# A state-space block with a quantised FFN: operands shifted by three elements and a new order in four engine lists

## What was changed

`hy` (the scan's result, gated in place) and `g_row` (ln_g) now start three elements into a wider buffer, so that each row of them starts 12 bytes later than before, relative to the buffers they are combined with. The lists of all four engines are in a new order, and what used to open the list of a step (the end of the previous batch's convolution, silu(z) of the first chunks, the first output tiles) now partly closes the list of the step before, or the other way round. Operations and their waits stay as they were.

```diff
@@ -97,7 +97,8 @@
         b_mask = sb("b_mask", [P, 2])
         cw = sb("cw", [P, NCH, TAPS])
         cb = sb("cb", [P, NCH])
-        g_row = sb("g_row", [P, DM])
+        g_rows = sb("g_rows", [P, DM + TAPS])
+        g_row = g_rows[:, TAPS - 1:TAPS - 1 + DM]
         bias_hi = sb("bias_hi", [P, DM], F32R)
         bias_rows = sb("bias_rows", [P, DM], F32R)
         decay = sb("decay", [P, 1])
@@ -125,7 +126,8 @@
         tap0 = sb("tap0", [P, 2, SEQ])
         xc = sb("xc", [P, NCH, SEQ])
         sz = sb("sz", [P, SEQ])
-        hy = sb("hy", [P, NCH, SEQ])
+        hy_rows = sb("hy_rows", [P, NCH, SEQ + TAPS])
+        hy = hy_rows[:, :, TAPS - 1:TAPS - 1 + SEQ]
         y_hi = sb("y_hi", [P, NCH, SEQ], F32R)
         y_lo = sb("y_lo", [P, NCH, SEQ], F32R)
         s_hi = sb("s_hi", [P, SEQ], F32R)
@@ -499,20 +501,19 @@
 
             def step(s):
                 prev, here, nxt = s - 1, s, s + 1
-                conv_tap0(here, 2)
-                conv_tap0(here, 3)
-                gate(here, 1)
+                rstd_2(prev, 0)
                 rstd_1(nxt, 0)
+                rstd_1(nxt, 1)
                 gate(here, 2)
-                rstd_1(nxt, 1)
-                rstd_2(prev, 0)
-                dequantise(here, 0)
-                gate(here, 3)
                 scale_g(prev, 0)
-                dequantise(here, 1)
                 if first(nxt):
                     prepare_b()
                     prepare_bias()
+                if first(nxt):
+                    w_out_low()
+                dequantise(here, 0)
+                gate(here, 3)
+                dequantise(here, 1)
                 y_low(here, 0)
                 y_low(here, 1)
                 y_low(here, 2)
@@ -520,9 +521,10 @@
                 conv_tap0(nxt, 0)
                 scale_g(prev, 1)
                 conv_tap0(nxt, 1)
-                if first(nxt):
-                    w_out_low()
                 gate(nxt, 0)
+                conv_tap0(nxt, 2)
+                gate(nxt, 1)
+                conv_tap0(nxt, 3)
 
             every_step(pool, step)
             rstd_2_pair(0)
@@ -695,44 +697,44 @@
 
             def step(s):
                 prev, here, nxt = s - 1, s, s + 1
-                silu_z(here, 0)
-                taps(here, 3)
-                silu_x(here, 1)
-                silu_z(here, 1)
-                silu_x(here, 2)
-                silu_x(here, 3)
-                squares(prev, 0)
-                silu_z(here, 2)
-                s_high(here)
                 normalise(nxt, 0)
-                silu_z(here, 3)
-                normalise(nxt, 1)
                 if first(nxt):
                     w_in_high(0)
-                norm_2(prev, 0)
+                normalise(nxt, 1)
+                silu_z(here, 3)
                 xn_high(nxt, 0)
-                xn_high(nxt, 1)
-                y_high(here, 0)
-                y_high(here, 1)
-                xd_high(here, 0)
-                if first(nxt):
-                    w_in_high(1)
-                y_high(here, 2)
                 if first(nxt):
                     b_exponential()
                     mask_b()
+                xn_high(nxt, 1)
+                y_high(here, 0)
+                if first(nxt):
+                    w_ffn_high()
+                y_high(here, 1)
+                xd_high(here, 0)
+                y_high(here, 2)
+                if first(nxt):
+                    w_in_high(1)
+                y_high(here, 3)
                 xd_high(here, 1)
-                y_high(here, 3)
+                if first(nxt):
+                    w_x_and_out_high()
                 taps(nxt, 0)
                 squares(prev, 1)
-                if first(nxt):
-                    w_x_and_out_high()
                 taps(nxt, 1)
-                if first(nxt):
-                    w_ffn_high()
                 norm_2(prev, 1)
+                taps(nxt, 2)
                 silu_x(nxt, 0)
-                taps(nxt, 2)
+                silu_z(nxt, 0)
+                silu_x(nxt, 1)
+                taps(nxt, 3)
+                silu_z(nxt, 1)
+                squares(here, 0)
+                silu_x(nxt, 2)
+                silu_x(nxt, 3)
+                silu_z(nxt, 2)
+                s_high(nxt)
+                norm_2(here, 0)
 
             every_step(act, step)
             squares_pair(0)
@@ -869,50 +871,50 @@
 
             def step(s):
                 prev, here, nxt = s - 1, s, s + 1
+                slot_free(prev, (y_ready, NCH * prev + 4, prev))
+                t_deq(prev, 1)
+                slot_free(here, (xd_lo_ready, 2 * prev + 1, prev))
+                x_half(here, 1)
+                slot_free(here, (xd_lo_ready, 2 * prev + 2, prev), (xn_lo_ready, 2 * here + 1, here))
+                x_half(here, 2)
+                out_tile(prev, 0)
+                out_tile(prev, 1)
+                slot_free(here, (tap1_done, NCH * here + 1, here))
+                z_half(here, 0)
+                slot_free(here, (tap1_done, NCH * here + 2, here))
+                x_half(here, 3)
+                slot_free(here, (sz_ready, NCH * here + 1, here))
+                z_half(here, 1)
+                out_tile(prev, 2)
+                out_tile(prev, 3)
+                slot_free(here, (sz_ready, NCH * here + 2, here))
+                z_half(here, 2)
+                out_tile(prev, 4)
+                slot_free(here, (tap1_done, NCH * here + 3, here))
+                s_product(here)
                 out_tile(prev, 5)
+                slot_free(here, (tap1_done, NCH * here + 4, here))
+                z_half(here, 3)
                 slot_free(here, (s_lo_ready, here + 1, here))
                 cb_product(here, 0)
                 slot_free(here, (sz_ready, NCH * here + 3, here))
                 cb_product(here, 1)
+                out_tile(prev, 6)
+                slot_free(nxt, (y_ready, NCH * here + 1, here))
+                t_norm(nxt, 0)
                 slot_free(here, (sz_ready, NCH * here + 4, here))
                 cb_product(here, 2)
-                slot_free(nxt, (y_ready, NCH * here + 1, here))
-                t_norm(nxt, 0)
-                out_tile(prev, 6)
                 slot_free(nxt, (y_ready, NCH * here + 2, here))
                 t_norm(nxt, 1)
+                out_tile(prev, 7)
+                if first(nxt):
+                    w_ffn_transposes()
+                slot_free(here, (xn_lo_ready, 2 * nxt + 1, nxt), (y_ready, NCH * here + 1, here))
+                cb_product(here, 3)
                 slot_free(here, (y_ready, NCH * here + 3, here))
                 t_deq(here, 0)
-                out_tile(prev, 7)
-                slot_free(here, (xn_lo_ready, 2 * nxt + 1, nxt), (y_ready, NCH * here + 1, here))
-                cb_product(here, 3)
                 slot_free(nxt, (xn_lo_ready, 2 * nxt + 2, nxt))
                 x_half(nxt, 0)
-                slot_free(here, (y_ready, NCH * here + 4, here))
-                t_deq(here, 1)
-                slot_free(nxt, (xd_lo_ready, 2 * here + 1, here))
-                x_half(nxt, 1)
-                if first(nxt):
-                    w_ffn_transposes()
-                slot_free(nxt, (xd_lo_ready, 2 * here + 2, here), (xn_lo_ready, 2 * nxt + 1, nxt))
-                x_half(nxt, 2)
-                out_tile(here, 0)
-                out_tile(here, 1)
-                slot_free(nxt, (tap1_done, NCH * nxt + 1, nxt))
-                z_half(nxt, 0)
-                out_tile(here, 2)
-                slot_free(nxt, (tap1_done, NCH * nxt + 2, nxt))
-                x_half(nxt, 3)
-                slot_free(nxt, (sz_ready, NCH * nxt + 1, nxt))
-                z_half(nxt, 1)
-                out_tile(here, 3)
-                out_tile(here, 4)
-                slot_free(nxt, (sz_ready, NCH * nxt + 2, nxt))
-                z_half(nxt, 2)
-                slot_free(nxt, (tap1_done, NCH * nxt + 3, nxt))
-                s_product(nxt)
-                slot_free(nxt, (tap1_done, NCH * nxt + 4, nxt))
-                z_half(nxt, 3)
 
             every_step(pe, step)
 
@@ -1124,60 +1126,60 @@
             def step(s):
                 prev, here, nxt = s - 1, s, s + 1
                 token_stats(nxt, 0)
+                conv_tap1(here, 2)
+                scan(here, 1)
+                conv_tap2(here, 3)
+                aggregate(nxt, 0)
+                block_inverse(here, 1)
+                conv_tap1(here, 3)
                 take_tile(prev, 2)
-                conv_tap2(here, 2)
-                aggregate(nxt, 0)
-                conv_tap1(here, 2)
-                conv_tap2(here, 3)
-                conv_tap1(here, 3)
                 mean_var(nxt, 0)
-                scan(here, 1)
                 take_tile(prev, 3)
-                scan(here, 2)
                 token_stats(nxt, 1)
                 aggregate(nxt, 1)
+                scan(here, 2)
+                mean_var(nxt, 1)
+                take_tile(prev, 4)
                 quantise(here, 0)
```

(44 more changed lines are left out.)

## What the kernel has to compute

```python
xn = layernorm(x)
# SSM branch
x_inner, z = split(xn @ W_in.T)                    # 512 + 512 channels
x_conv = silu(causal_conv(x_inner, 4 taps) + conv_b)
h_t = 0.95 * h_{t-1} + x_conv_t                    # along the tokens
s_C = (x_conv @ W_x.T)[16:]
y = (h * (s_C @ exp(B_log).T) * silu(z)) @ W_out.T
a = layernorm(xn + y) * ln_g + ln_b
# FFN branch: xn and its weight rounded in blocks of 32 to an fp6 grid
f = dequant(quant(xn)) @ dequant(quant(W)).T + bias
out = x + a + f
```

## Where the time went without the edit

| | before |
|---|---|
| median of the runs | 267.52 us (266.11 to 269.21) |
| the profiled execution | 267.0 us, span 265.1 us |
| TensorE busy | 216.9 us (82%) |
| VectorE busy | 226.8 us (86%) |
| GpSimd busy | 202.3 us (76%) |
| ScalarE busy | 159.8 us (60%) |
| mean granted TensorE clock | 0.95 of full speed |
| chain that ended last | POOL 31%, DVE 19%, PE 18%, issue 16%, ACT 10%, DMA 4% |

### Profiler output for the unedited kernel

The page is one execution under the profiler, slowest core; times in us unless marked ns, Lnnn a source line. Parts: engine busy times, 40 slices in busy tenths (PEclk is TensorE's granted clock), DMA queues, the critical chain, the costliest instruction groups (busy, mean ns, idle before and its releaser), DMA issues.

```text
span 265.1 us, 3798 instructions
## 1 busy us (share of the span) xinstructions
PE 216.9 (82%) x1252; PEld 181.2 (68%) x1252; DVE 226.8 (86%) x335; ACT 159.8 (60%) x258; POOL 202.3 (76%) x127
## 2 busy tenths in 40 slices
PE   0369957788999999869999878799999998576970
PEld 0348735357898957768988746688988587476960
DVE  4899999998999799588899999589999999784355
ACT  2798573468843656728976174838957443763450
POOL 1427999999738699979496899968597989983152
PEclk9999997979999999979999999979999999959995
DMA  7955000000000000005202000000202000002204
GB/s 237 280 187 157 1 2 0 0 1 0 0 2 1 2 0 1 2 0 159 79 2 79 0 0 0 0 0 0 79 0 79 0 2 0 0 0 83 79 0 158
DMA packets 10773, 11.12 MB, mean 42 GB/s; under 512 B 648, under 2 KB 10120, under 8 KB 10760
## 3 DMA queue, kind: packets, MB, share of 16 engines
q1 hardware_dynamic: 9488, 9.96, 11.5%
q10 hardware_dynamic: 1272, 0.99, 1.4%
HBM read 6.76 MB, written 4.19 MB: 41 GB/s over the span
## 4 chain that ended last, share of the span: by engine, by line
POOL 31%; DVE 19%; PE 18%; issue 16%; ACT 10%; DMA 4%; POOLq 1%; DVEq 0%; ACTq 0%; SPq 0%
POOL hy L409 10%; POOL xc L401 7%; POOL rstd_now L387 4%; DVE hy L1028 4%; DVE xc L999 4%; PE slot L756 3%; DMA y<-fx 3%; PE obank L852 2%; PE obank L859 2%; PE obank L851 2%; PE slot L760 2%; PE slot L762 2%; PE slot L761 2%; ACT xn L590 2%; DVE fx L1079 2%
## 5 line engine op out<-in xcount | busy, mean ns | idle before, releaser
L760 PE MATMUL slot<-xn_hi,w_in_lo 128*128 128x512 f32 x128 | 53.1, 415 | 6.6 <-ACT sz L634 3.7
L401 POOL TENSOR_TENSOR xc<-xc,tap 128x1021 f32<-128x1021 f32 x16 | 46.1, 2883 | 14.8 <-DVE xc L999 14.8
L761 PE MATMUL slot<-xn_lo,w_in_hi 128*128 128x512 f32 x128 | 51.9, 406 | 0.0
L762 PE MATMUL slot<-xn_hi,w_in_hi 128*128 128x512 f32 x128 | 51.8, 405 | 0.0
L409 POOL TENSOR_TENSOR hy<-hy,sz 128x1024 f32<-128x1024 f32 x16 | 48.9, 3058 | 1.3 <-ACT sz L634 1.3
L1028 DVE TENSOR_TENSOR_SCAN hy<-decay,xc 128x1024 f32<-128x1024 f32 x16 | 45.4, 2840 | 0.6 <-ACT xc L639 0.6
L999 DVE SCALAR_TENSOR_TENSOR xc<-slot,cw,xc 128x1023 f32<-128x1023 f32 (+1 forms) x32 | 40.2, 1264 | 1.8 <-ACT tap L627 1.3
L760 PEld LDWEIGHTS slot<-xn_hi,w_in_lo 128*128 128x128 f32 x128 | 24.9, 195 | 17.3 <-ACT sz L634 4.6
L852 PE MATMUL obank<-w_out_hi,y_hi 128*128 128x256 f32 x128 | 34.1, 296 | 0.0
L851 PE MATMUL obank<-w_out_lo,y_hi 128*128 128x256 f32 x128 | 34.0, 293 | 0.0
L639 ACT ACTIVATE xc<-xc 128x1024 f32<-128x1024 f32 x16 | 17.0, 1061 | 24.6 <-POOL xc L401 24.6
(11 more groups left out here) (105 smaller groups left out, 529.1 us busy)
## 6 DMA issues: line engine op xcount, KB each, us to landing
y<-fx SPq DMA_DIRECT2D x7, 512.0 KB, 2.9
x_in<-L_attn_x SPq DMA_DIRECT2D x3, 1024.0 KB, 5.6
x_in<-L_attn_x SPq DMA_DIRECT2D x2, 512.0 KB, 4.0
rs<-L_attn_W_in SPq DMA_DIRECT2D x2, 512.0 KB, 9.0
fx<-L_attn_W_out SPq DMA_DIRECT2D x1, 512.0 KB, 12.4
y<-fx SPq DMA_DIRECT2D x2, 256.0 KB, 2.1
fx<-L_ffn_weight ACTq DMA_DIRECT2D x1, 256.0 KB, 6.7
xc<-L_attn_B_log ACTq DMA_DIRECT2D x1, 256.0 KB
```

The lines of the kernel that those rows point to most:

```text
L401: pool.tensor_tensor(xc[:, c, TAPS - 1:], xc[:, c, TAPS - 1:], tap0[:, c % 2, 0:n], ALU.add).then_inc(conv_ready, 1)
L760: pe.matmul(dst, w_lo, m_hi, start=first, stop=False)
L761: pe.matmul(dst, w_hi, m_lo, start=False, stop=False)
L762: return pe.matmul(dst, w_hi, m_hi, start=False, stop=last)
```

## Expected

No single engine was taken to bound the steady stretch; the chain passes between TensorE, VectorE and GpSimd. Shift and early `rstd_1` take 9 us off 267.5, the setup adds 1: about 259.5 us, range 251 to 267.

## Timing with the edit

Run time went down by 4.8%.

The changed kernel takes 254.38 us (253.12 to 255.08), the kernel before in the same comparison 266.81 us: a ratio of 0.9516, 95% interval 0.9439 to 0.9593, which is 12.4 us less by the medians and 12.9 by the ratio. The profiled execution has a span of 252.2 us instead of 265.1.

A forecast was written before the change was run, and what follows sets the result against it.

The forecast's parts named there:

- the sum: Whole kernel: 267.5 - 9 + 1, about 259.5 us; the 9 is some 3 us from each of three periods.
- The shift: GpSimd's gate, `y_low`, `scale_g`: 0.38 us less each, 3.4 us a full step, perhaps a third on the chain, 1.1.
- the early `rstd_1`: GpSimd's list: both `rstd_1` ahead of gate 2 spare the chain that gate's 2.40 us, about 2 us a step.
- TensorE's floor: TensorE's busy share, 49.15/54 of 58.06, is about 53 us a step; at most 5 us a step can go.
- The setup: Kernel's start: `w_out_low` precedes the first convolution add, TensorE's first projection follows the FFN weight's transposes; 1 us lost.
- The way to slower: ScalarE's squares before `silu_x` of chunk 2 delay scan 2: 5 us a step, about 274 us; slower 0.12.

## Looking back

### Why the kernel became faster, and where the prediction stood

The main cause is the new order of the four lists. With the shift taken back, the new order alone took 255.82 us, by the ratio 9.8 us less than before; the shift alone took 262.51 us, 3.3 less; both together gave 12.9 by the ratio, 12.4 by the medians. The order acts on TensorE. Cut at the product that TensorE does once a batch with `w_x_t` (the S product), the kernel has two full steps in its middle. In them TensorE's idle time fell from 5.7 and 4.2 us to 0.9 and 1.5, and the same matmuls took 2.2 and 1.6 us less, at a granted clock of 1.00 instead of 0.97 on the average. These two steps hold 11.4 of the 12.9 us between the two profiled executions (265.1 and 252.2 us). With the new order alone the idle time was 2.0 and 1.5 us and the clock 1.00 as well. The chain that ended last, 31% GpSimd before, is now 57% TensorE.

In both steps before, the lower clock came about 1 us behind a wait of 2.3 us for an output tile's PSUM bank. But such a wait does not always bring it: with TensorE's old list in the changed kernel TensorE waited 2.4 us for a bank and kept a clock of 1.00. Why the clock stays up in the new order is not shown.

- **The forecast of 259.5 us (251 to 267)** held 254.38; the direction was right, and the 8 us forecast were 12.4. That the range held is in part luck: of the 9 us that the sum took off, 6 were put down to an exchange which by itself gave 1.1.
- **The shift.** It was said that the gate, `y_low` and `scale_g` would go from 2.38 to 2.00 us, and that a third of it would count, 1.1 us a step or 3.3 in all. The gate and `y_low` went to 2.00 and 1.98 us, and the shift alone gave 3.3 us. `scale_g` did not move (2.42 us), so 27 operations gained, not 34. The sum's agreement is partly luck: with the shift alone the three periods became 0.9, 0.9 and 0.8 us shorter in the profiled execution, and another 2.3 us came from the end of the kernel, which the sum had left out.
- **The failed step: the early `rstd_1`.** The prediction put the order's gain, 2 us a step, on the two powers of the next batch's layer norm (`rstd_1`) going ahead of gate 2, GpSimd's product of chunk 2 with silu(z). That exchange alone, in the old lists, gave 1.1 us (265.38 against 266.2 us; 0.1 to 2.1 by the interval). The later gate holds back silu(z) of chunk 3, which overwrites the buffer that the gate reads, and TensorE waited 3.2 us, in the first batch, for the PSUM slot which that silu(z) frees. The chain had been read as if gate 2 were a wait that could be taken out; it was work that another engine needed next. What the exchange is worth inside the new lists was not measured.
- **What stands in its place.** An output tile's wait for its bank, 2.3 us of TensorE with matmuls at 0.21 instead of 0.12 us behind it, was the largest single place found: VectorE's `take_tile` 5, which frees the bank, moved ahead of `xn_low` gave 3.4 us alone (1.1 to 5.8). No other change of one or two places in the old lists gave more, and two of them (`take_tile` 5 and an earlier `finish`) with the shift came only to 262.86 us. In the changed kernel TensorE's old list costs 16.6 us (270.97, slower than before), about 5.6 of them in the setup, and GpSimd's old list 8.9 us (263.33). The sum of these two is over twice the order's gain: the lists are worth what they are only with each other.
- **The size of the gain.** TensorE's floor was put at about 53 us a step, so that at most 5 us a step could go; the full steps take 50.9 and 52.1, and the first became 7.1 us shorter. The floor was worked out from busy time at a mean clock of 0.97; at 1.00 the busy time was shorter. The floor was no term of the sum, though. The sum had 3 us for each of three periods, and they became 0.9, 7.1 and 4.3 us shorter, 12.3 instead of 9; the time behind the last S product, for which it had no term, became 2.9 us shorter.
- **The setup** was to cost 1 us; the first S product starts 2.2 us later. It was put down to `w_out_low` ahead of the first convolution add and to the transposes of the FFN weight. By the trace the first add waited for VectorE when `w_out_low` was done (from 28.16 to 30.11 us). TensorE did wait 2.2 us for the data of these transposes, but its first projection, at 20.57 us instead of 17.07, waited another 2.0 us for `xn_low`. And ahead of the S product TensorE stood still for 5.2 us until the last silu(x) ended, whose convolution add GpSimd's new list has behind gate 1.
- **The way to slower.** The squares ahead of silu of chunk 2 were feared, with 5 us a step. ScalarE does wait for VectorE's tiles before the squares, 16.7 us over the whole kernel. VectorE's scans waited only 1.5 us, once, for silu(x), and TensorE's S product 0.9 us, once (at 148.13 us, and there the chain that ended last does pass through tile, squares and silu). The path is real, but it cost under 1 us of TensorE.

What VectorE's and ScalarE's new lists give by themselves was not measured, and so neither was which exchange of the order counts most.

### What to carry to other kernels

When several engines work through fixed lists, look at the idle time of the engine that will bound the kernel, by batch, and at what each of its waits is for; its share of the chain of waits before the change says little (18% before, 57% after). A gain read off the chain is lost again when the work that is pushed back is what another engine needs next: try the exchange alone, and expect exchanges not to add. Busy time at a clock that is partly reduced is no floor: the same matmuls took 52.2 us at a mean of 0.97 and 50.0 to 50.6 at 1.00.

### What the runs showed of the hardware

GpSimd's two-input operation on float32 depends on where its inputs start. With `hy` at the start of its buffer, the gate and `y_low` take 2.36 to 2.40 us for 1024 elements beside no scan; with `hy`, their first input, moved into the wider buffer they take about 2.00, as the convolution's add does, whose first input starts three elements into its row. The rows of the wider buffer are 1,028 elements long, so `hy` starts 3, 7, 11 and 15 elements later than before in the four chunks, and not three in each; all four give the same 2.00. With the second input moved by three elements and read again for each of four rows (`scale_g`) it stays at 2.4. Whether the direction or the repeated row matters was not tried, and neither was a shift by one or two elements.

GpSimd and VectorE hold each other up. Before, a power on 128x4 elements took 3.00 us beside a scan, where it takes 1.00 in the changed order, and the scan took 2.90 us, where it takes 2.28 elsewhere. The scan started at 161.18 us, while a gate ran on GpSimd until 161.94; the power ended at 164.88, 0.8 us behind the scan's end at 164.08. GpSimd's and VectorE's lines of before:

```profile
159.54 2.40 POOL L409 TENSOR_TENSOR hy<-hy,sz 128x1024 f32<-128x1024 f32 x1
161.88 3.00 POOL L387 TENSOR_TENSOR rstd_now<-ve,minus_half 128x4 f32<-128x4 f32 x1
```

```profile
148.63 2.28 DVE L1028 TENSOR_TENSOR_SCAN hy<-decay,xc 128x1024 f32<-128x1024 f32 x1
...
161.18 2.90 DVE L1028 TENSOR_TENSOR_SCAN hy<-decay,xc 128x1024 f32<-128x1024 f32 x1
```

The Trainium skill, "SBUF — State Buffer", section "SBUF: two separate sides", says that the two engines share a pair of ports as an exclusive lock: a VectorE operation with two inputs from SBUF, or a GpSimd operation that reads SBUF, holds it for the whole instruction if it starts first, and the other waits. The trace agrees: the scan lasted about as long as the gate's rest and its own 2.28 us, 0.76 + 2.28 against 2.90, and the power about as long as the scan's rest and its own 1.00.

The order alone took 10.1 us of busy time from GpSimd (202.3 to 192.2) and 9.5 from VectorE (226.8 to 217.3), without one operation less. The mean gate went from 3.06 to 2.58 us, the convolution's add from 2.88 to 2.48, the scan from 2.84 to 2.61; that all of it is time in which one engine held up the other was not shown.
